# Layer 0's clamp behind the exponential with its sums on TensorE, a third bank for second products, and the first heads loaded during the projections

## The chip, the core and the metric

The kernel runs on one core of a Trainium2 chip. The metric is the device time of one execution in microseconds, the median of several runs. Engines are named as in the profile: PE is TensorE's matmul, PEld its weight load, DVE is VectorE, ACT is ScalarE, POOL is GpSimd, SP is the engine that issues the DMAs.

## What is computed

Eight layers on x (2 x 512 x 256), each added to its input (normalized first), with a context of 2 x 1024 x 256. The change touches four of the attentions:

```python
x = x + _L0_xattn_ref(_layernorm(x), ctx, ...)   # 16 heads of 64, rotary keys, scores clamped, softmax over 1024 keys
x = x + _L1_xattn_ref(_layernorm(x), ctx, ctx, ...)   # 16 heads of 16, sparsemax
x = x + _L2_ffn_ref(_layernorm(x), ...)   # self-attention, 16 heads of 16, softmax over 512 keys, then a mixture of experts
x = x + _L3_xattn_ref(_layernorm(x), ctx, ...)   # 16 heads of 16, softmax over 1024 keys
```

Each is `softmax(q k^T) v` (sparsemax in L1), in float32, for 2 batches of 512 queries. In the kernel and the profile, layer 0's attention is "l0a", L1's "l1", L2's feed-forward "m2", L3's attention "l3".

## The kernel before

The program runs its stages one after the other. A stage is a block in which every engine has its own list of instructions, ordered by hand, with semaphores between the engines; a block ends when all its engines are done.

**Layer 0's attention**, `rope_attention`. A "group" n is one batch and a pair of heads: 16 groups, each of 8 chunks t of 128 keys. Scores are made with keys on the partitions and both heads' 512 queries side by side, 128 x 1024 in two PSUM banks (there are two such places). In a group, PE runs for each t: `scores(t)` (L462: high and low part of q, two heads), `value_product(t - 2)` (L472), and at fixed t one of the five `project` units of the next group (L436 queries, L440 keys, L446 values) or, at t = 4, `denominators` of the last group (L480). Between them stand DVE's `clip` (L553, from PSUM to SBUF, to -11 .. 11), ACT's `exponentials` (L622, from SBUF), and POOL's running sum of the 8 chunks' exponentials (L662), whose column sums the denominators' matmuls make. `scores(t)` waits for `clip(t - 2)`, as that frees its banks. DVE's list holds, beside the clips, the low part of q (L519), the rotation of the next keys (L532 to L546) and at t = 6 `finish` of the last group: a reciprocal (L560) and a product (L563).

**Projections of the other attentions**, `project_heads`. A unit is a product of 128 x 512 (4 of q; of k 8 in l1 and l3, 4 in m2): PE (L726), ACT copies it to SBUF, DVE splits it into a high part (L756, a CAST) and a low part (L758, a subtraction), SP stores both to DRAM (L705, L707), with three buffers of each. Then 128-row blocks of v (PE L733, DVE L765 into `v_all`), which is stored by two DMAs (L710). POOL fills `v_all` at the start (L772, L774). The block ends when all stores have landed.

**Dense attention of m2 and l3**, `dense_attention`, the next block. A group n is four heads of a batch: 8 groups, of 4 chunks (m2) or 8 (l3). SP loads q (L817), k (L820, each twice for 32 of the 128 partitions) and v (L823) of groups 0 to 2 first, later ones as buffers come free; `qk_loaded` counts all five DMAs of a group. POOL fills the other half of `qa` and `ka` (L848, L849). First pairs (`first_pair`, L871; 8 a group in m2, 16 in l3) make scores with queries on the partitions, whose row maxima DVE takes (L948); `turn` (L879) transposes them, `cut` splits them in two parts, and SP places these in rows of `qa`. With them, `second` (L887) makes shifted scores with keys on the partitions, ACT the exponentials (L1004), `value_products` (L895) the outputs and, by a column of ones in v, the sums. Banks: 0 to 3 pairs, 4 and 5 second products, 6 outputs, 7 turn and denominators. PE's order in a chunk: pair, two second products, pair, two second products, then at t = 1 `denominators` of the last group (L906) and last the value products of chunk t - 1. Pairs run 12 (m2) or 20 (l3) ahead, so the last steps have none. ACT copies a group's output (L1007). At the end reciprocals (L967) are spread (L914) and multiplied in (L977), in two halves: six groups during group 7, two behind it.

```python
                if i >= 2:
                    pe.wait_ge(exp_done, i - 1)
                nc.tensor.matmul(ps[:, 4 + i % 2, :], ka[:, buf, h, t * P:(t + 1) * P], qa[:, buf, h, :],
```

Of the kernel before, what the change touches and what calls it, by code (L numbers as in the profile page):

```python
# [12 lines left out]
P = 128  # L13
# [332 lines left out]
def rope_attention(nc, name, ps, ones, q_t, ctx_t, w_dram, cos_dram, sin_dram, o_all):  # L346
# [10 lines left out]
    SCALE = DH ** -0.5  # L357
    NC_ = NK // P
# [3 lines left out]
    PROJECT_AT, DENOMINATORS_AT = (0, 1, 4, 4, 6), 4  # L362
    LOW_QUERIES_AT, ROTATE_AT, LOW_KEYS_AT, FINISH_AT = 1, (2, 4), (5, 6), 6
    HIGH_QUERIES_AT, HIGH_KEYS_AT, VALUES_AT = 0, (3, 5), (4, 6)
    with Stage(nc, name) as s:
# [58 lines left out]
        def _(pe):  # L424
# [28 lines left out]
            def scores(n, p, t):  # L453
# [5 lines left out]
                pe.wait_ge(clip_done, NC_ * n + t + 1)  # L459
# [32 lines left out]
            def step(n, b, g, p, last, after):  # L492
                for t in range(NC_):
# [19 lines left out]
        def _(dve):  # L513
# [84 lines left out]
        def _(act):  # L598
# [19 lines left out]
            def exponentials(n, t):  # L618
                act.wait_ge(clip_done, NC_ * n + t + 3)
# [34 lines left out]
        @block.gpsimd  # L654
        def _(pool):
            def step(n, b, g, p, last, after):
                pool.wait_ge(den_made, n + 1)
                for t in range(1, NC_):
                    pool.wait_ge(exp_done, NC_ * n + t + 1 + SLOTS)
                    if t > 1:  # L660
                        pool.wait_ge(summed, NC_ * n + t + SLOTS)
                    nc.gpsimd.tensor_tensor(prob_sum[:, p, :], probs[:, 0, :] if t == 1 else prob_sum[:, p, :],  # L662
                                            probs[:, t % SLOTS, :], ALU.add).then_inc(summed, 2 if t == 1 else 1)

            over_groups(pool, lambda: None, step)


def project_heads(nc, name, ps, x_t, kv_t, nk, w, bias, bv_dram, loaded, q_parts, k_parts, v_groups):
# [5 lines left out]
    with Stage(nc, name) as s:  # L674
# [14 lines left out]
        units = [(0, m, b, 0) for m in range(KC) for b in range(B)]  # L689
        units += [(1, m, b, j) for m in range(KC) for b in range(B) for j in range(nk // BANK)]  # L690
# [10 lines left out]
        def _(sp):  # L701
            sp.dma_start(bv[:, :], bv_dram.partition_broadcast(P)).then_inc(bv_loaded, 16)
            for u, (what, m, b, j) in enumerate(units):
# [3 lines left out]
                sp.dma_start(dest(what, 1, m, b, j), lo[:, u % 3, :].bitcast(F32)).then_inc(lo_stored[u % 3], 16)  # L707
            for b in range(B):
# [4 lines left out]
            sp.wait_ge(v_stored, 32)  # L713
            for j in range(3):
# [62 lines left out]
def dense_attention(nc, name, ps, ident, slot_pick, spread, nk, q_parts, k_parts, v_groups, o_all):  # L777


    G, S, BUFS = 8, 4, 3  # L780
# [9 lines left out]
    LOADS = 16 * 5  # L790
# [1902 lines left out]
```

## Time and profile before

| | us |
|---|---|
| median of 3 runs | 3883.99 (3883.28 to 3884.93) |
| the profiled execution's own time | 3882.62 |
| its span, first to last instruction | 3880.5 |
| PE busy | 2609.7 (67%) |
| DVE busy | 2520.9 (65%) |
| ACT busy | 1473.8 (38%) |
| POOL busy | 589.0 (15%) |
| mean granted clock of TensorE | 0.825 of full speed |

Of the span, layer 0's attention takes 92 to 640 us, m2's projections and attention 2817 to 2997, l3's 3317 to 3641. The shares are means over stages with different limits, so each stage is read by itself: busy time in a stretch first, then the timeline and the waits there. "Granted clock" is the TensorE clock that the throttle allowed, with 1.00 for 2.4 GHz.

### The profile page before, as it was taken

What the parts mean: (1) busy time and instruction counts of PE and PEld (TensorE: products, weight loads), DVE (VectorE), ACT (ScalarE), POOL (GpSimd) and SP (SyncE); (2) the same over time, 40 slices, a digit from 0 to 9 for tenths busy, and PEclk for the clock granted to TensorE, in tenths of its full rate; (3) what the DMA queues carried; (4) which work ended last, traced back from release to release, by engine and by line L of the source; (5) the groups of instructions that cost most, each with busy time, mean ns of one, the idle gap of its engine ahead of it and who ended that gap; (6) DMA issues with size and microseconds to landing.
All of it is one profiled execution on the core that took longest, in us unless ns stands there. A gap on an engine that the chain in (4) does not pass through costs nothing. (4 is left out here: it accounts for less than half of the span.)

```text
span 3880.5 us, 38725 instructions
## 1 busy us (share of the span) xinstructions
PE 2609.7 (67%) x11365; PEld 1661.5 (43%) x11366; DVE 2520.9 (65%) x4807; ACT 1473.8 (38%) x2226; POOL 589.0 (15%) x255
## 2 busy tenths in 40 slices
PE   2888887352433222334799994878778697699678
PEld 2443334230111111112688883555433586344367
DVE  4989885757777888774445552556555455566377
ACT  2444441214667667664222222222135122156321
POOL 0554453000000000000221210111110111200021
PEclk8999898575666566666899997899889798699889
DMA  1000000031000000000111101000041110522011
GB/s 56 13 12 9 13 8 18 16 140 44 22 23 1 22 22 22 22 1 32 49 41 49 49 8 46 1 0 0 8 135 46 33 43 19 183 50 61 18 37 35
DMA packets 46338, 136.43 MB, mean 35 GB/s; under 512 B 8568, under 2 KB 18816, under 8 KB 41600
## 3 DMA queue, kind: packets, MB, share of 16 engines
q1 hardware_dynamic: 46208, 135.01, 11.7%
q8 instruction: 43, 0.70, 0.1%
q14 instruction: 87, 0.71, 0.1%
HBM read 106.28 MB, written 28.31 MB: 35 GB/s over the span
## 5 line engine op out<-in xcount | busy, mean ns | idle before, releaser
L1373 ACT ACTIVATE l1a_over_s<-l1a_sc_s,l1a_ntau_s 128x1024 bf16<-128x1024 f32 x272 | 312.2, 1148 | 149.1 <-DVEq L1401 141.1
L1199 PE MATMUL ps<-ident,l1a_worst_s 128*1 128x128 f32 x8 | 3.0, 370 | 484.4 <-DVEq L1460 484.4
L1692 PE MATMUL ps<-m1e_x_part_s,m1e_up_part_s 128*128 128x512 f32 x1296 | 297.9, 391 | 22.0 <-POOL m1e_up_part_s L1788 15.9
L1254 DVE MAX8 l1a_cand_s<-ps 128x8 f32<-128x128 f32 x1024 | 218.6, 284 | 136.4 <-PE ps L1159 130.4
L1692 PEld LDWEIGHTS ps<-m1e_x_part_s,m1e_up_part_s 128*128 128x128 f32 x1296 | 243.8, 189 | 74.0 <-issue 23.7
L662 POOL TENSOR_TENSOR l0a_prob_sum_s<-l0a_prob_sum_s,l0a_probs_s 128x1024 f32<-128x1024 f32 x96 | 233.3, 2431 | 229.3 <-ACT l0a_probs_s L622 224.4
L622 ACT ACTIVATE l0a_probs_s<-l0a_clipped_s 128x1024 f32<-128x1024 f32 x128 | 135.5, 1058 | 308.6 <-DVE l0a_clipped_s L553 307.6
L1159 PE MATMUL ps<-l1a_ka_s,l1a_qa_s 128*128 128x512 f32 x256 | 146.4, 591 | 109.8 <-ACT l1a_sc_s L1325 89.6
L1325 ACT ACTIVATE l1a_sc_s<-ps 128x512 f32<-128x512 f32 x256 | 153.0, 598 | 171.8 <-DVE l1a_cand_s L1254 171.8
L1199 PEld LDWEIGHTS ps<-ident,l1a_worst_s 128*1 128x1 f32 x8 | 0.6, 79 | 491.2 <-issue 428.4
L948 DVE TENSOR_REDUCE l3a_shift_s<-ps 128x1 f32<-128x1024 f32 x128 | 151.3, 1220 | 86.9 <-PE ps L871 86.6
L1735 ACT ACTIVATE m1e_act_out_s<-ps 128x512 f32<-128x512 f32 x108 | 64.6, 598 | 346.7 <-PE ps L1692 346.7
L1004 ACT ACTIVATE l3a_probs_s<-ps 128x512 f32<-128x512 f32 x256 | 139.1, 595 | 116.9 <-PE ps L887 109.9
L462 PE MATMUL ps<-l0a_q_hi_s,l0a_k_parts_s 128*128 128x512 f32 x256 | 126.2, 493 | 76.9 <-DVE l0a_clipped_s L553 74.5
L553 DVE TENSOR_SCALAR l0a_clipped_s<-ps 128x1024 f32<-128x1024 f32 x128 | 153.6, 1220 | 27.0 <-PE ps L462 25.6
L1777 DVE SCALAR_TENSOR_TENSOR x_rows<-ps,m_cw,x_rows 128x256 f32<-128x256 f32 x216 | 91.8, 479 | 109.3 <-PE ps L1706 109.3
L1706 PE MATMUL ps<-m1e_down_part_s,m1e_h_part_s 128*128 128x256 f32 x1296 | 157.8, 284 | 3.6 <-PE ps L1692 3.6
L1706 PEld LDWEIGHTS ps<-m1e_down_part_s,m1e_h_part_s 128*128 128x128 f32 x1296 | 156.0, 192 | 7.4 <-issue 7.4
L1159 PEld LDWEIGHTS ps<-l1a_ka_s,l1a_qa_s 128*128 128x128 f32 x256 | 58.0, 233 | 232.1 <-DVE l1a_cand_s L1254 146.2
L1444 DVE TENSOR_SCALAR_CACHE_REDUCE l1a_over_s<-l1a_sc_s,l1a_tau_s 128x1024 bf16<-128x1024 f32 x128 | 154.2, 1274 | 1.3 <-DVE l1a_ntau_s L1414 1.3
L472 PE MATMUL ps<-l0a_probs_s,l0a_v_s 128*64 128x512 f32 x512 | 150.6, 670 | 5.6 <-ACT l0a_probs_s L622 4.0
L1764 DVE TENSOR_TENSOR m1e_h_s<-m1e_act_out_s,ps 128x512 f32<-128x512 f32 x108 | 74.2, 687 | 111.8 <-ACT m1e_act_out_s L1735 110.6
(516 smaller groups left out, 5978.3 us busy)
## 6 DMA issues: line engine op xcount, KB each, us to landing
m1ew_up_s<-m_up SPq DMA_DIRECT2D x9, 1536.0 KB, 6.5
l1a_ka_s<-l_k_parts SPq DMA_DIRECT2D x16, 512.0 KB, 7.7
l3a_ka_s<-l_k_parts SPq DMA_DIRECT2D x16, 512.0 KB, 8.2
m1ew_down_s<-m_down SPq DMA_DIRECT2D x9, 768.0 KB, 4.2
l0a_w_s<-l_w SPq DMA_DIRECT2D x16, 384.0 KB, 2.9
m3ew_up_s<-m_up SPq DMA_DIRECT2D x6, 768.0 KB, 4.1
l_v_groups<-l1p_v_all_s SPq DMA_DIRECT2D x2, 2048.0 KB, 7.1
l1a_qa_s<-l_q_parts SPq DMA_DIRECT2D x16, 256.0 KB, 5.9
```

What stands on the lines that cost most here:

```text
L472: ins = nc.tensor.matmul(ps[64 * h:64 * h + 64, 6, :], v[:, p, t, 64 * h:64 * h + 64], probs[:, t % SLOTS, h * NQ:(h + 1) * NQ], start=(t ...
L553: nc.vector.tensor_scalar(clipped[:, t % SLOTS, :], ps[:, 2 * (t % 2):2 * (t % 2) + 2, :].rearrange("p a n -> p (a n)"), 11.0, -11.0, ALU. ...
L662: nc.gpsimd.tensor_tensor(prob_sum[:, p, :], probs[:, 0, :] if t == 1 else prob_sum[:, p, :], probs[:, t % SLOTS, :], ALU.add).then_inc(su ...
L948: nc.vector.reduce_max(shift[:, n % 2, rows * k:rows * k + rows], ps[:, 2 * (i % 2):2 * (i % 2) + 2, :].rearrange("p (r j) n -> p r (j n)" ...
L1004: nc.scalar.activation(probs[:, t % 2 * S + h, :], ps[:, 4 + i % 2, :], ACT.Exp).then_inc(exp_done, 1)
L1159: nc.tensor.matmul(ps[:, f % 2, :], qa[:, buf, h, t * P:(t + 1) * P], ka[:, buf, h, j * BANK:(j + 1) * BANK], start=True, stop=True).then_ ...
L1254: ins = nc.vector.max(T["cand"][:, r, 8 * (c + j * 4):8 * (c + j * 4) + 8], ps[:, f % 2, c * P:(c + 1) * P])
L1325: nc.scalar.activation(T["sc"][:, r, j * BANK:(j + 1) * BANK], ps[:, f % 2, :], ACT.Copy).then_inc(rows_kept, 1)
L1373: nc.scalar.activation(T["over"][:, :], T["sc"][:, r, :], ACT.Relu, bias=T["ntau"][:, r:r + 1], accum_out=T["total"][:, r:r + 1]).then_inc ...
L1444: own.done(nc.vector.tensor_scalar(T["over2"][:, r % 2, :], T["sc"][:, r, :], tau[:, r:r + 1], 0.0, ALU.is_gt, ALU.add, accum_out=count[:, ...
L1692: ins = nc.tensor.matmul(ps[:, 2 * (u % 2) + way, :], up_parts[a][:, k, way, c, :], x_parts[b][:, k, half * BANK:(half + 1) * BANK], start ...
L1706: ins = nc.tensor.matmul(ps[:, 4 + n % 4, 0:D], h_parts[a][:, e * chunks + c, t * P:(t + 1) * P], down_parts[b][:, e * chunks + c, :], sta ...
```

## The change

Layer 0: ACT takes the exponential straight from PSUM; DVE clips the exponentials in place, between exp(-11) and exp(11), in SBUF; the scores of chunk t wait for the exponential of t - 2, the value product for the clip. `clipped`, `prob_sum`, POOL's loop and `denominators` are gone. Behind each value product two matmuls with ones make the sums in bank 7; ACT copies that bank to SBUF (`den`), where the reciprocal reads it.

Dense attention: second products have banks 4 to 6 and wait for the exponential of three before; outputs move to bank 7. The turn and the denominators take places in the ring of banks 0 to 3 (`pair_place`, `turn_place`); the first turn comes after 18 (10 in m2) pairs. The denominators of six groups come together in group 7 at t = 0, the spreads at t = 1 to 3, the last two together at the end. v has its own semaphore, which value products wait for.

Projections: the tiles `qa`, `ka`, `v` belong to a new class, `HeadTiles`, and live from the projections on. POOL fills them behind `v_all`. The units come batch by batch. Behind the unit stores SP waits for the first batch's stores to land and issues q and k loads of groups 0 to 2, then the v stores, then (both landed) the v loads. l1 takes only the new order of units.

```diff
@@ rope_attention
-                pe.wait_ge(clip_done, NC_ * n + t + 1)
+                pe.wait_ge(exp_done, NC_ * n + t + 1)
...
-                pe.wait_ge(exp_done, NC_ * n + t + 1 + SLOTS)
+                    pe.wait_ge(den_copied, n + 1)
+                pe.wait_ge(clip_done, NC_ * n + t + 1 + SLOTS)
...
+                for h in range(2):
+                    ins = nc.tensor.matmul(ps[64 * h:64 * h + 64, 7, :], ones[:, 0:64],
                                            probs[:, t % SLOTS, h * NQ:(h + 1) * NQ], start=(t == 0), stop=(t == NC_ - 1))
...
-                dve.wait_ge(scored, NC_ * n + t + 1)
-                dve.wait_ge(exp_done, NC_ * n + t + 1)
-                nc.vector.tensor_scalar(
-                    clipped[:, t % SLOTS, :], ps[:, 2 * (t % 2):2 * (t % 2) + 2, :].rearrange("p a n -> p (a n)"),
-                    11.0, -11.0, ALU.min, ALU.max).then_inc(clip_done, 1)
+                dve.wait_ge(exp_done, NC_ * n + t + 3)
+                nc.vector.tensor_scalar(probs[:, t % SLOTS, :], probs[:, t % SLOTS, :], HIGHEST, LOWEST,
+                                        ALU.min, ALU.max).then_inc(clip_done, 1)
...
-                nc.vector.reciprocal(rden[:, :], ps[:, 7, :]).then_inc(rden_ready, 1)
+                nc.vector.reciprocal(rden[:, :], den[:, :]).then_inc(rden_ready, 1)
...
-                act.wait_ge(summed, NC_ * n + t + 1)
-                nc.scalar.activation(probs[:, t % SLOTS, :], clipped[:, t % SLOTS, :], ACT.Exp).then_inc(exp_done, 1)
+                nc.scalar.activation(probs[:, t % SLOTS, :],
+                                     ps[:, 2 * (t % 2):2 * (t % 2) + 2, :].rearrange("p a n -> p (a n)"),
+                                     ACT.Exp).then_inc(exp_done, 1)
...
+                nc.scalar.activation(den[:, :], ps[:, 7, :], ACT.Copy).then_inc(den_copied, 1)
@@ class HeadTiles
+    def fill(self, pool):
+        for buf in range(self.BUFS):
+            pool.memset(self.qa[64:128, buf, :, :].bitcast(F32), 0.0).then_inc(self.filled, 1)
+            pool.memset(self.ka[64:128, buf, :, :].bitcast(F32), 1.0).then_inc(self.filled, 1)
@@ project_heads
-        units = [(0, m, b, 0) for m in range(KC) for b in range(B)]
-        units += [(1, m, b, j) for m in range(KC) for b in range(B) for j in range(nk // BANK)]
+        units = [(what, m, b, j) for b in range(B) for m in range(KC)
+                 for what, j in [(0, 0)] + [(1, j) for j in range(nk // BANK)]]
...
+            if tiles is not None:
+                for j in range(3):
+                    sp.wait_ge(hi_stored[j], 16 * len(range(j, U // 2, 3)))
+                    sp.wait_ge(lo_stored[j], 16 * len(range(j, U // 2, 3)))
+                for n in range(tiles.BUFS):
+                    tiles.load_qk(sp, n)
             for b in range(B):
                 sp.wait_ge(v_ready, (b + 1) * TV // B)
...
             sp.wait_ge(v_stored, 32)
+            if tiles is not None:
+                for n in range(tiles.BUFS):
+                    tiles.load_v(sp, n)
...
+                pool.wait_ge(v_cleared, 2)
+                tiles.fill(pool)
@@ dense_attention
-                if i >= 2:
-                    pe.wait_ge(exp_done, i - 1)
-                nc.tensor.matmul(ps[:, 4 + i % 2, :], ka[:, buf, h, t * P:(t + 1) * P], qa[:, buf, h, :],
+                if i >= 3:
+                    pe.wait_ge(exp_done, i - 2)
+                nc.tensor.matmul(ps[:, 4 + i % 3, :], ka[:, buf, h, t * P:(t + 1) * P], qa[:, buf, h, :],
...
-                    if t == 1 and n > 0:
-                        denominators(n - 1)
                     if t == TURN_AT and n < G - 1:
                         turn(n + 1)
-                    if n == G - 1 and t < 3:
-                        spread_pair(t)
+                    if n == G - 1 and t == 0:
+                        denominators(0)
+                    if n == G - 1 and 1 <= t <= 3:
+                        spread_pair(t - 1)
```

How the lists of the engines stand before and after, at three places.

PE in layer 0, in the middle of a group: t = 4 and the chunk after it, before.

```order
L462 MATMUL ps<-l0a_q_lo_s,l0a_k_parts_s 128x512
L470 REGISTER_ALU
L472 MATMUL ps<-l0a_probs_s,l0a_v_s 64x512 x2
L431 REGISTER_ALU
L440 MATMUL ps<-l_c_t,l0a_w_s 128x512 x2
L433 REGISTER_ALU
L446 MATMUL ps<-l0a_w_s,l_c_t 128x128 x8
L480 MATMUL ps<-l0a_prob_sum_s,ones 64x512 x2
L462 MATMUL ps<-l0a_q_hi_s,l0a_k_parts_s 128x512
```

And with the change, two chunks:

```order
L471 MATMUL ps<-l0a_probs_s,l0a_v_s 64x512 x2
L474 MATMUL ps<-l0a_probs_s,ones 64x512 x2
L457 REGISTER_ALU
L460 MATMUL ps<-l0a_q_hi_s,l0a_k_parts_s 128x512
L460 MATMUL ps<-l0a_q_lo_s,l0a_k_parts_s 128x512
L460 MATMUL ps<-l0a_q_hi_s,l0a_k_parts_s 128x512
L460 MATMUL ps<-l0a_q_lo_s,l0a_k_parts_s 128x512
L469 REGISTER_ALU
L471 MATMUL ps<-l0a_probs_s,l0a_v_s 64x512 x2
L474 MATMUL ps<-l0a_probs_s,ones 64x512 x2
```

The two matmuls with ones stood once a group (L480); now they stand behind every value product (L474).

SP in l3, from the last unit store to the first pairs' loads, before (l3p is the projections, l3a the attention; the branches are the change of block).

```order
L707 DMA l_k_parts<-l3p_lo_s 32x4x512
L710 DMA l_v_groups<-l3p_v_all_s 128x4x1024 x2
L38 UNCONDITIONAL_BRANCH
L812 UNCONDITIONAL_BRANCH
L817 DMA l3a_qa_s<-l_q_parts 32x1x2048
L820 DMA l3a_ka_s<-l_k_parts 32x4096
```

And with the change (l3h are the tiles of `HeadTiles`; the q and k rows come six times each):

```order
L721 DMA l_k_parts<-l3p_lo_s 32x4x512
L669 DMA l3h_qa_s<-l_q_parts 32x1x2048
L672 DMA l3h_ka_s<-l_k_parts 32x4096
...
L730 DMA l_v_groups<-l3p_v_all_s 128x4x1024 x2
L678 DMA l3h_v_s<-l_v_groups 128x1024 x3
L38 UNCONDITIONAL_BRANCH
L847 UNCONDITIONAL_BRANCH
```

The q and k loads have moved out of the attention's block, ahead of the v stores.

POOL in l3, before.

```order
L772 MEMSET l3p_v_all_s 128x8192
L774 MEMSET l3p_v_all_s 128x256
L38 UNCONDITIONAL_BRANCH
L845 UNCONDITIONAL_BRANCH
L848 MEMSET l3a_qa_s 64x2048
L849 MEMSET l3a_ka_s 64x4096
```

And with the change (the pair of fills stands three times):

```order
L795 MEMSET l3p_v_all_s 128x8192
L797 MEMSET l3p_v_all_s 128x256
L663 MEMSET l3h_qa_s 64x2048
L664 MEMSET l3h_ka_s 64x4096
...
L38 UNCONDITIONAL_BRANCH
L866 UNCONDITIONAL_BRANCH
L868 MEMSET l3a_rden_parts_s 64x512
```

The six fills have moved from the attention's block into the projections', right behind the fills of `v_all`.

## Rows read from the trace of the kernel before

Times are microseconds. A timeline row has its start, its length, engine, line, operation, out<-in, how many instructions it holds and, in brackets, the idle time before it and what ended that. A row of rows 1 has the stretch, its length, the busy time of PE, PEld, DVE, ACT and POOL, the granted clock, the DMA share and GB/s.

**Rows 1.** Busy time by stretch: layer 0, l3's chunks, l3's last group.
```profile
124.00:597.00 473.00, 405.50 (x1550) 190.33 (x1551) 426.13 (x414) 201.37 (x263) 232.79 (x96) 0.92 0.03 10
3402.00:3632.00 230.00, 225.34 (x1005) 97.50 (x1009) 139.40 (x131) 143.16 (x263) 9.02 (x5) 0.99 0.20 47
3605.30:3632.90 27.60, 23.87 (x104) 7.53 (x104) 4.00 (x7) 17.86 (x33) 0.00 (x0) 1.00 0.00 1
```

**Rows 2.** Timeline of PE, layer 0: the stalls of two groups.
```profile
331.43 0.79 PE L462 MATMUL ps<-l0a_q_hi_s,l0a_k_parts_s 128*128 128x512 f32 x1 [5.28 <-DVE l0a_clipped_s L553]
...
608.15 0.80 PE L462 MATMUL ps<-l0a_q_hi_s,l0a_k_parts_s 128*128 128x512 f32 x1 [7.24 <-DVE l0a_clipped_s L553]
```

**Rows 3.** Timeline of PE, layer 0, undisturbed stretch.
```profile
341.02 0.50 PE L462 MATMUL ps<-l0a_q_hi_s,l0a_k_parts_s 128*128 128x512 f32 x1
...
342.15 1.08 PE L472 MATMUL ps<-l0a_probs_s,l0a_v_s 128*64 128x512 f32 x4
343.15 1.98 PE L440 MATMUL ps<-l_c_t,l0a_w_s 128*128 128x512 f32 x4
344.98 1.95 PE L446 MATMUL ps<-l0a_w_s,l_c_t 128*128 128x128 f32 x16
346.85 1.08 PE L480 MATMUL ps<-l0a_prob_sum_s,ones 128*64 128x512 f32 x4
```

**Rows 4.** PE timeline near layer 0's end; group of L553; operation of L2072.
```profile
625.84 1.94 PE L472 MATMUL ps<-l0a_probs_s,l0a_v_s 128*64 128x512 f32 x8
...
L553 DVE TENSOR_SCALAR l0a_clipped_s<-ps 128x1024 f32<-128x1024 f32 x128 | 153.6, 1220 | 27.0 <-PE ps L462 25.6
...
L2072 DVE TENSOR_SCALAR f_tmp_s<-f_tmp_s x8: 693/693/695, 775.6 to 793.7; 128x1024 f32<-128x1024 f32 x8
```

**Rows 5.** Waits of l3's chunks (total, times, longest); timeline of PE there.
```profile
PEld ps L887 <- ACT l3a_probs_s L1004: 57.0, 146, 1.0
...
3465.29 0.61 PE L906 MATMUL ps<-l_o_all,slot_pick 128*24 128x512 f32 x1
...
3467.11 0.73 PE L871 MATMUL ps<-l3a_ka_s,l3a_qa_s 128*128 128x512 f32 x2
3467.69 0.62 PE L887 MATMUL ps<-l3a_qa_s,l3a_ka_s 128*128 128x512 f32 x2
3468.15 0.62 PE L871 MATMUL ps<-l3a_ka_s,l3a_qa_s 128*128 128x512 f32 x2
...
3469.68 1.07 PE L895 MATMUL ps<-l3a_probs_s,l3a_v_s 128*32 128x512 f32 x8
3470.68 0.74 PE L871 MATMUL ps<-l3a_ka_s,l3a_qa_s 128*128 128x512 f32 x2
```

**Rows 6.** Timelines of SP and PE at the start of m2 and l3.
```profile
2833.43 0.52 SPq L707 DMA_DIRECT2D m_k_parts<-m2p_lo_s  x1
...
2853.01 2.08 PE L871 MATMUL ps<-m2a_ka_s,m2a_qa_s 128*128 128x512 f32 x4 [14.62 <-DMA m2a_v_s<-m_v_groups]
...
3341.97 0.52 SPq L707 DMA_DIRECT2D l_k_parts<-l3p_lo_s  x1
...
3373.43 0.79 PE L871 MATMUL ps<-l3a_ka_s,l3a_qa_s 128*128 128x512 f32 x1 [19.59 <-DMA l3a_v_s<-l_v_groups]
```

**Rows 7.** DMA issues (KB, landing) in 3369:3370.5, 3347:3355; operation L750; POOL's timeline, l3.
```profile
l3a_v_s<-l_v_groups SPq DMA_DIRECT2D x1, 512.0 KB, 20.7
...
l_v_groups<-l3p_v_all_s SPq DMA_DIRECT2D x2, 2048.0 KB, 6.6
...
L750 DVE TENSOR_SCALAR l3w_bias_s<-l3w_bias_s x1: 6909/6909/6909, 3317.1 to 3317.1; 128x2 f32<-128x2 f32 x1
...
3317.04 6.93 POOL L772 MEMSET l3p_v_all_s<- 128x8192 f32 x1 [62.09 <-POOLq L38]
...
3361.31 1.80 POOL L848 MEMSET l3a_qa_s<- 64x2048 f32 x1 [36.73 <-POOLq L38]
3363.06 3.51 POOL L849 MEMSET l3a_ka_s<- 64x4096 f32 x1
```

More of the change, by code:

```diff
@@ L357, in rope_attention @@
     SCALE = DH ** -0.5
+    HIGHEST, LOWEST = float(np.exp(11.0)), float(np.exp(-11.0))
     NC_ = NK // P
@@ L652, in _ @@
             over_groups(act, first, step)
[L654 to L665, printed above, removed]
@@ L800, in dense_attention @@
         rden_parts = s.sb("rden_parts", [P, NQ], F32R)
-        filled, zeroed = s.sem("filled"), s.sem("zeroed")
-        qk_loaded = [s.sem(f"qk_loaded{j}") for j in range(BUFS)]
+        zeroed = s.sem("zeroed")
         pair_made, pair_used = s.sem("pair_made"), s.sem("pair_used")
@@ L846, in _ @@
         def _(pool):
-            for buf in range(BUFS):
-                pool.memset(qa[64:128, buf, :, :].bitcast(F32), 0.0).then_inc(filled, 1)
-                pool.memset(ka[64:128, buf, :, :].bitcast(F32), 1.0).then_inc(filled, 1)
             pool.memset(rden_parts[64:128, :].bitcast(F32), 0.0).then_inc(zeroed, 1)
@@ L894, in value_products, with denominators @@
                 for h in range(S):
-                    ins = nc.tensor.matmul(ps[32 * h:32 * h + 32, 6, :], v[:, n % BUFS, t, h, :],
+                    ins = nc.tensor.matmul(ps[32 * h:32 * h + 32, VALUES, :], v[:, n % BUFS, t, h, :],
                                            probs[:, t % 2 * S + h, :], start=(t == 0), stop=(t == NC_ - 1))
                 ins.then_inc(pv_done, 1)
-            def denominators(n):
-                half = 0 if n < HALVES[0][1] else 1
+            def denominators(half):
                 begin, end = HALVES[half]
-                m, at = 4 * (end - begin), 28 - 4 * (n - begin)
-                pe.wait_ge(o_copied, n + 1)
-                if half == 1 and n == begin:
-                    pe.wait_ge(rden_ready, 1)
-                nc.tensor.matmul(ps[64:64 + m, 7, :], slot_pick[:, at:at + m], o_all[:, n, :],
-                                 start=(n == begin), stop=(n == end - 1)).then_inc(den_made, 1)
+                m, at = 4 * (end - begin), LAST + 4 * half
+                pe.wait_ge(o_copied, end)
+                pe.wait_ge(pair_used, at - 1)
+                for n in range(begin, end):
+                    pick = 28 - 4 * (n - begin)
+                    ins = nc.tensor.matmul(ps[64:64 + m, 2 * (at % 2), :], slot_pick[:, pick:pick + m], o_all[:, n, :],
+                                           start=(n == begin), stop=(n == end - 1))
+                ins.then_inc(den_made, 1)
             def spread_pair(i):
                 half = 0 if i < 3 else 1
+                at = LAST + 1 + half + i
                 pe.wait_ge(rden_lo, half + 1)
-                pe.wait_ge(pair_used, ALL + i - 1)
+                pe.wait_ge(pair_used, at - 1)
                 for j in range(2):
-                    ins = nc.tensor.matmul(ps[:, 2 * (i % 2) + j, :], spread[64:128, 2 * i + j - HALVES[half][0], :],
+                    ins = nc.tensor.matmul(ps[:, 2 * (at % 2) + j, :], spread[64:128, 2 * i + j - HALVES[half][0], :],
                                            rden_parts[64:128, :], start=True, stop=True)
                 ins.then_inc(pair_made, 1)
-            for i in range(EARLY):
+            for i in range(PAIRS + 2):
                 first_pair(i)
             turn(0)
+            for i in range(PAIRS + 2, EARLY):
+                first_pair(i)
             for n in range(G):
@@ L936, in _ @@
                 value_products(n, NC_ - 1)
-            denominators(G - 1)
+            denominators(1)
             spread_pair(3)
@@ L963, in reciprocals @@
                 hi, lo = slice(64, 64 + 4 * (end - begin)), slice(96, 96 + 4 * (end - begin))
-                dve.wait_ge(den_made, end)
+                dve.wait_ge(den_made, half + 1)
                 if half == 0:
                     dve.wait_ge(zeroed, 1)
-                nc.vector.reciprocal(rden[hi, :], ps[hi, 7, :]).then_inc(rden_ready, 1)
+                nc.vector.reciprocal(rden[hi, :], ps[hi, 2 * ((LAST + 4 * half) % 2), :]).then_inc(rden_ready, 1)
                 dve.wait_ge(rden_ready, half + 1)
+                nc.vector.sem_inc(pair_used, 1)
                 nc.vector.tensor_copy(rden_parts[hi, :], rden[hi, :]).then_inc(rden_hi, 1)
```

133 lines of the change are left out of this document (74 added, 59 removed).

## The prediction

> **What bounds the kernel now.** I first read the busy time of two stretches [rows 1]. In layer 0 (124 to 597 us) DVE is busy 426 of 473 us, PE 405 and the granted clock is 0.92. In l3's attention (3402 to 3632) PE is busy 225 of 230 at clock 0.99: a PE that never rests keeps its full clock there.
>
> Next I read the timeline of PE in layer 0. Each head pair ("group", 16 of them, 8 key chunks each) has one stall, behind DVE's clip, 5 to 7 us long [rows 2]; the rows after it are long ones (0.79 us for a first score product where the undisturbed stretch has 0.50 [rows 2, 3]). So the clock drops to its lower level (1.2 GHz) behind each stall. The two stalls shown lie eight groups apart: (608.15 - 331.43) / 8 = 34.59 us a group. The work of a group at full clock comes from an undisturbed stretch [rows 3]: scores 341.02 to 342.15 = 1.13 us, values 342.15 to 343.15 = 1.00, so 2.13 a chunk; a projection unit of 512 columns 343.15 to 344.98 = 1.83; a unit of values 344.98 to 346.85 = 1.87; the denominators 1.08. Together 8 x 2.13 + 3 x 1.83 + 2 x 1.87 + 1.08 = 27.4. The remaining 7.2 us are the stall and the low clock behind it. DVE sets the pace: clips of 1.22 us [rows 4], a reciprocal, and its other work.
>
> In the dense attentions (m2, l3) I read the timeline of PE and the waits. A chunk of l3 takes 3470.68 - 3467.11 = 3.57 us: four couples of products and a block of values of 1.00. Within it PE's weight loads for second products (L887) wait for ACT's exponentials, 57 us in 146 pieces, since only two banks hold second products [rows 5]. ACT and DVE themselves are busy 143 and 139 us of 230 there [rows 1], some 2.2 us a chunk. Last I read how m2 and l3 begin: ahead of the first pair PE waits 14.6 and 19.6 us for the loads [rows 6].
>
> **The change, part by part.**
>
> *Layer 0: sums.* 128 chunks gain two matmuls in column halves (four passes). Their price is in the trace: two value blocks back to back (eight passes) take 1.94 us, one 1.08 [rows 3, 4], so four passes more cost 0.86. Bounds: 0.86, and a whole block of 1.00 as it stands between others. I take 0.86, as the sums follow the values directly with the same moving data. A group becomes 27.4 - 1.08 + 8 x 0.86 = 33.15 us of PE work.
>
> *Layer 0: what no longer holds PE.* Scores wait for the exponential, which reads PSUM itself, and not for the clip; the clip moves to a place where only the values wait, two chunks later, and gets shorter: 1.22 from PSUM [rows 4], and 0.69 for the same shape from SBUF in another stage [rows 4]. DVE's work was 426 / 473 of 34.59 = 31.2 us a group [rows 1]; 8 x 0.53 less leaves 27. GpSimd's 112 sums (96 of them, 233 us, in that stretch) go. ACT gets one copy of 128x512 a group more, and was 43% busy [rows 1]. Reciprocal and scaling still sit between two clips, but the values lag two chunks (2 x 2.99 us) behind the scores, so I find no stall, and without a stall the clock stays up. So PE bounds the group: 33.15 for 34.59, times 14 whole groups = -20; the first and the last add little. I take **-20**; with sums at 1.00 it is 34.3, about **-4**.
>
> *l3's chunks.* A third bank lets second products run one exponential further ahead. Two products that don't wait start 3468.15 - 3467.69 = 0.46 apart from the next two, so the least for a chunk is 4 x 0.46 + 1.00 = 2.84 [rows 5]. I take 3.06 (-0.51), as the first couple behind the values needs 0.58, and a turn now stands in the ring of first pairs once a group; ACT and DVE, at 2.2, fit in. Seven of eight chunks have the pauses: -3.6 a group. The denominators' matmul, which costs 3467.11 - 3465.29 - 1.00 = 0.82 at t = 1 [rows 5], leaves groups 1 to 6: -4.4. In group 7, 27.6 us with PE busy 23.9 [rows 1], the six denominators come in a row at t = 0 (6 x 0.82 = 4.9), and a reciprocal follows that chunks must cover; against that stand 3.7 us in which PE rests: +1. The second batch at the end has one matmul more: +0.8. Sum: -3.6 - 6 x 4.4 + 1.8 = **-28**. Nothing at least (ACT's pace stays) and -43 at most (2.84 a chunk).
>
> *m2's chunks.* Four a group: -3 x 0.51 in group 0, and with the denominators -2.35 in each of 1 to 6; in group 7 half of l3's rest stands against the same batch, +3, and +0.8 at the end: **-12**. Nothing at least. A first cut that comes one reduction sooner, the order of l1's units, and the v loads (issued last, but needed only after all first pairs of group 0) I cost at nothing: each lies beside the longer wait below.
>
> *The earlier loads.* Twelve loads of the first three groups' q and k now go on SP's queue behind the unit stores and ahead of the two v stores; the projections' end still waits for both v stores, and first pairs can only start after that end. Where the sum of before stands: the last unit store is issued at 3341.97, POOL begins the next block at 3361.31, first pair 3373.43 [rows 6, 7]. The queue serves in order: the last of fifteen loads, 512 KB, lands 20.7 us behind its issue at about 3369.8, where a store of 2048 KB alone takes 6.6 [rows 7]. So the fifteen take from 3361.3 to 3390.5, 29 us, and the twelve about 24. The v stores follow them: 2 x 6.6 us. From 3342 this gives 3342 + 24 + 13 = 3379, and the first pair some 3380 instead of 3373.4: **+6.7**, although the pair itself no longer waits for its loads. In m2, with two thirds and half of the bytes, 2833.4 + 16 + 7 = 2857, first pair 2858 for 2853.0 [rows 6]: **+5**.
>
> *The fills.* Six memsets move from the attention block (where DVE idles) into the unit phase: 3 x (1.80 + 3.51) = 15.9 us in l3, 6 x 1.80 = 10.8 in m2 [rows 7]. A DVE operation on two elements a row took 6.91 us while a memset of 6.93 us ran beside it [rows 7]: one kept the other out. Each unit needs two DVE operations from SBUF to SBUF, and the stores, and so the loads, follow them. I bound the delay by nothing and by the whole 15.9 and 10.8, and take three quarters in l3, **+12**, and a little over half in m2, **+6**, since units already wait for stores at times.
> By the Trainium skill (SBUF — State Buffer, section "SBUF: two separate sides") the shared port is an exclusive lock, for DVE operations in a two-port mode, and for those with two SBUF inputs only against a GpSimd operation that reads SBUF. A memset reads none, so by that rule the second operation of a unit would pass freely and the delays would be an estimated 10 and 5, 3 us less than my sum; no row of before shows a two-input operation beside a memset.
>
> **Sum**: -20 - 28 - 12 + 6.7 + 12 + 5 + 6 = -30 against the profiled execution's 3882.6, so 3852.3; that execution lies 1.4 below the median of 3884.0, so I predict **3854**.
>
> **Rivals.**
> - *The fills cost nothing* (20%): DVE's unit operations run beside the memsets, as the queue of stores may be the real pace. For: units do pause for stores and ACT. Against: the 6.91 us row. Then 3854 - 18 = **3836**.
> - *The sums cost a full block* (14%): 1.00 instead of 0.86, PE at the old pace in layer 0: 3854 + 16 = **3870**.
> - *DVE stalls layer 0 again* (10%, the slower side): clip 7 waits behind reciprocal and scaling in DVE's order; if that reaches the value product, PE stalls and its clock drops as today. With today's stall of 5.28 us [rows 2] and the rest of the 7.2 at low clock in 15 groups, on top of 33.15 us of work, it is +108: **3962**. For: the order of DVE's list is unchanged. Against: two chunks of slack. From 30 / 15 = 2.0 us a group on, the whole change is a loss.
> - *The third bank gives nothing, as ACT remains the bound* (5%): 3854 + 34 = **3888**, no change. Against: ACT's work is 2.2 us in a chunk of 3.57.
>
> **How the numbers follow.** My forecast gets 51%. The range takes in the first two rivals and the bounds of the fills (down by 18, up by 9 in all): **3831 to 3874**. A measurement of this kernel can tell about 0.2%, 7.8 us, from no change. Faster by more: forecast, first and second rival, 0.85 in all; within: the fourth, 0.05; slower: the third, 0.10.
>
> **What would show it.** Layer 0's group near 33.2 us with no PE wait on the clip and no long rows; a sum block adding 0.86 to each value block; l3's chunk near 3.06; l3's first pair near 3392 less what layer 0 and m2 gave, measured from the projections' first memset (3317.0 [rows 7]; 75 us behind it, 56.4 before); CASTs in the unit phase that last as long as a memset. A layer 0 group above 34.6, or a first pair that comes no later than before, would prove the sum wrong.

## The result

| | us |
|---|---|
| before, median of 5 runs | 3883.28 (3879.98 to 3884.93) |
| with the change, median of 5 runs | 3866.5 (3859.48 to 3869.77) |
| ratio | 0.9956, 95% interval 0.9943 to 0.9969 |
| predicted | 3854, range 3831 to 3874 |
| the change's profiled execution, its span | 3863.3 |

The change is 17 us faster, a little over half of the 30 that were forecast. The two traces say where it went. Each stage is measured from the projections' first memset (the start of m2 or l3), so that what happened before it drops out:

| | before | change | difference | predicted |
|---|---|---|---|---|
| l1's first memset (all up to there: layer 0) | 831.04 | 808.67 | -22.4 | -20 |
| m2, start to first pair | 35.5 | 45.3 | +9.8 | +11 |
| m2, first pair to last output copy | 142.6 | 143.3 | +0.8 | -12 |
| l3, start to first pair | 56.4 | 71.65 | +15.3 | +18.7 |
| l3, first pair to last output copy | 259.5 | 236.2 | -23.3 | -28 |
| sum | | | -19.8 | -30 |

The other +2.6 up to the spans' -17.2 lies in the stages between and behind: +1.5 from l1 to m2's start, -0.2 from m2's last output copy to l3's start, +1.4 behind l3's last copy. (The predicted -12 and -28 each hold +0.8 for what lies behind the last copy.) m2 and l3 together come out at +2.6 as well: layer 0 gives the whole gain.

**Layer 0.** Busy time of the same stretch as [rows 1] (columns as there):

```profile
124.00:597.00 473.00, 470.58 (x2004) 216.70 (x2004) 325.30 (x423) 218.08 (x286) 0.00 (x0) 1.00 0.03 10
```

PE is busy 470.6 of 473 us (405.5 before) at clock 1.00 (0.92), DVE 325 (426), POOL not at all. PE's timeline, one value block, the sums behind it, the next chunk's scores, to be held against [rows 3, 4]:

```profile
341.65 1.08 PE L471 MATMUL ps<-l0a_probs_s,l0a_v_s 128*64 128x512 f32 x4
342.56 1.03 PE L474 MATMUL ps<-l0a_probs_s,ones 128*64 128x512 f32 x4
343.51 0.50 PE L460 MATMUL ps<-l0a_q_hi_s,l0a_k_parts_s 128*128 128x512 f32 x1
```

From 341.65 to 343.51 values and sums take 1.86 us, where values alone took 1.00: the sums cost 0.86. Two reciprocals of DVE, six groups apart:

```profile
182.87 3.35 DVE L549 RECIPROCAL l0a_rden_s<-l0a_den_s 128x512 f32<-128x512 f32 x1
...
381.04 3.35 DVE L549 RECIPROCAL l0a_rden_s<-l0a_den_s 128x512 f32<-128x512 f32 x1
```

(381.04 - 182.87) / 6 = 33.03 us a group, for 34.59 [rows 2]; 33.15 was predicted.

**l3's chunks.** PE's timeline, as [rows 5]:

```profile
3441.62 0.74 PE L890 MATMUL ps<-l3h_ka_s,l3h_qa_s 128*128 128x512 f32 x2
3442.20 0.63 PE L906 MATMUL ps<-l3h_qa_s,l3h_ka_s 128*128 128x512 f32 x2
3442.66 0.62 PE L890 MATMUL ps<-l3h_ka_s,l3h_qa_s 128*128 128x512 f32 x2
3443.12 0.65 PE L906 MATMUL ps<-l3h_qa_s,l3h_ka_s 128*128 128x512 f32 x2
3443.70 1.06 PE L916 MATMUL ps<-l3a_probs_s,l3h_v_s 128*32 128x512 f32 x8
3444.70 0.72 PE L890 MATMUL ps<-l3h_ka_s,l3h_qa_s 128*128 128x512 f32 x2
```

A chunk is 3444.70 - 3441.62 = 3.08 us for 3.57; the couples of products (two pairs, or two second products) now start 0.46 or 0.58 apart. Groups 1 to 5 take 24.98 instead of 29.15.

**m2's groups.** Two of them by window, then PE's timeline in the first of the two, and the sum of that wait over all groups (total, times, longest):

```profile
2871.70:2888.15 16.45, 14.18 (x66) 6.64 (x67) 9.80 (x10) 9.06 (x17) 1.80 (x1) 0.90 0.37 82
2888.15:2903.14 14.99, 12.73 (x66) 6.33 (x67) 9.80 (x10) 8.97 (x18) 1.80 (x1) 1.00 0.39 89
```

```profile
2875.87 1.06 PE L916 MATMUL ps<-m2a_probs_s,m2h_v_s 128*32 128x512 f32 x8
2879.20 0.73 PE L890 MATMUL ps<-m2h_ka_s,m2h_qa_s 128*128 128x512 f32 x2 [2.27 <-DMA m2h_ka_s<-m_k_parts]
...
2882.04 1.94 PE L916 MATMUL ps<-m2a_probs_s,m2h_v_s 128*32 128x512 f32 x8
```

```profile
PE ps L890 <- DMA m2h_ka_s<-m_k_parts: 10.9, 5, 2.3
```

Five times, once a group, PE waits for the next buffer's k, 2.27 us in the first window, and in three of the five groups the clock falls behind that wait (0.90 in the first window; a value block of 1.94 where 1.06 stands in the row at 2875.87; 1.00 in the second). The loads that this waits for were issued at 2871.69, when the buffer came free: 7.5 us from release to use. The groups take 14.8 to 16.5 us, for 15.9 to 16.2 before. In the kernel before the same wait stood in these five groups, shorter: 5.6 us in all, 1.23 at most, with the granted clock at 1.00 in each of the five. The longest:

```profile
2909.93 0.73 PE L871 MATMUL ps<-m2a_ka_s,m2a_qa_s 128*128 128x512 f32 x2 [1.23 <-DMA m2a_v_s<-m_v_groups]
```

(It is named after the v load there, as one semaphore counted all five loads of a group.)

**The last group.** Windows of group 7 in m2 and l3, and PE's timeline in l3:

```profile
2962.36:2985.26 22.90, 18.96 (x66) 6.13 (x66) 8.31 (x9) 8.76 (x17) 0.00 (x0) 0.85 0.00 1
3579.17:3614.33 35.16, 30.58 (x114) 9.91 (x114) 8.31 (x9) 17.03 (x34) 0.00 (x0) 0.85 0.00 1
```

```profile
3580.74 5.33 PE L927 MATMUL ps<-l_o_all,slot_pick 128*24 128x512 f32 x12
3586.00 0.98 PE L906 MATMUL ps<-l3h_qa_s,l3h_ka_s 128*128 128x512 f32 x3
...
3590.80 1.22 PE L937 MATMUL ps<-l3a_rden_parts_s,spread 64*128 64x512 f32 x2 [3.11 <-DVE l3a_rden_parts_s L1000]
3591.95 1.93 PE L916 MATMUL ps<-l3a_probs_s,l3h_v_s 128*32 128x512 f32 x8
3593.82 2.28 PE L906 MATMUL ps<-l3h_qa_s,l3h_ka_s 128*128 128x512 f32 x4
```

35.16 us for 27.6 [rows 1] in l3, 22.90 for 15.29 in m2. The six denominators take 5.3 us (12 matmuls from 3580.74), then PE waits 3.11 us for the reciprocal's parts, and behind that wait blocks are long (1.93, 2.28 for four second products) and the group's clock is 0.85.

**The start of l3.** POOL's fills, then DVE's unit operations beside them:

```profile
3315.85 3.79 POOL L664 MEMSET l3h_ka_s<- 64x4096 f32 x1
3319.58 2.08 POOL L663 MEMSET l3h_qa_s<- 64x2048 f32 x1
```

```profile
3316.22 0.69 DVE L781 TENSOR_TENSOR l3p_lo_s<-l3p_full_s,l3p_hi_s 128x512 fp32r<-128x512 f32 x1
3316.83 3.09 DVE L779 CAST l3p_hi_s<-l3p_full_s 128x512 fp32r<-128x512 f32 x1
3319.95 0.69 DVE L781 TENSOR_TENSOR l3p_lo_s<-l3p_full_s,l3p_hi_s 128x512 fp32r<-128x512 f32 x1
3320.56 1.38 DVE L779 CAST l3p_hi_s<-l3p_full_s 128x512 fp32r<-128x512 f32 x1
```

The CAST (0.43 before) comes through only when the memset that ran when it came ends (3315.85 + 3.79 = 3319.64; the CAST ends at 3319.92), so it lasts 3.09 or 1.38 us; the subtraction (L781) passes in 0.69 whatever POOL does. The last unit store goes out 33.5 us after the start, for 24.9 before. SP's issues, the landing of the v stores, and PE's first pair:

```profile
3340.00 0.52 SPq L721 DMA_DIRECT2D l_k_parts<-l3p_lo_s  x1
3340.76 0.59 SPq L669 DMA_DIRECT2D l3h_qa_s<-l_q_parts  x1
...
3348.10 5.89 SPq L730 DMA_DIRECT2D l_v_groups<-l3p_v_all_s  x2
...
l_v_groups<-l3p_v_all_s SPq DMA_DIRECT2D x2, 2048.0 KB, 22.7
...
3378.15 2.04 PE L890 MATMUL ps<-l3h_ka_s,l3h_qa_s 128*128 128x512 f32 x4 [25.02 <-PEq L38]
```

The v stores land 22.7 us behind their issue (6.6 in [rows 7]), since the twelve loads ahead of them have to pass first; first pairs wait 25 us, not for their own loads any more but for the block's end (PEq L38).

### The profile page after: what moved, and what is told of

It reads as the page before. It is cut to its first block and busy times, and to the rows that moved or that the text cites. A ratio compares the mean times of both kernels' runs of the same rounds, so it can differ in the third digit from the quotient of the medians.

```text
span 3863.3 us, 39157 instructions
## 1 busy us (share of the span) xinstructions
PE 2639.0 (68%) x11814; PEld 1688.4 (44%) x11814; DVE 2407.8 (62%) x4807; ACT 1475.5 (38%) x2242; POOL 320.4 (8%) x143
## 5 line engine op out<-in xcount | busy, mean ns | idle before, releaser
L1722 PE MATMUL ps<-m1e_x_part_s,m1e_up_part_s 128*128 128x512 f32 x1296 | 299.1, 392 | 22.0 <-POOL m1e_up_part_s L1818 15.9
L543 DVE TENSOR_SCALAR l0a_probs_s<-l0a_probs_s 128x1024 f32<-128x1024 f32 x128 | 88.5, 691 | 150.3 <-ACT l0a_probs_s L610 149.9
L610 ACT ACTIVATE l0a_probs_s<-ps 128x1024 f32<-128x1024 f32 x128 | 131.1, 1024 | 104.5 <-PE ps L460 103.3
L1433 DVE SCALAR_TENSOR_TENSOR l1a_over_s<-l1a_sc_s,l1a_tau_s,l1a_zero_s 128x1024 bf16<-128x1024 f32 x112 | 136.4, 1282 | 3.3 <-DVE l1a_ntau_s L1463 2.0
L471 PE MATMUL ps<-l0a_probs_s,l0a_v_s 128*64 128x512 f32 x512 | 138.0, 617 | 0.3 <-ACT l0a_den_s L618 0.3
L1370 ACT ACTIVATE l1a_probs_s<-ps 128x1024 f32<-128x1024 f32 x128 | 129.7, 1020 | 10.6 <-PE ps L1208 10.6
```

The source lines that it names most:

```text
L610: nc.scalar.activation(probs[:, t % SLOTS, :], ps[:, 2 * (t % 2):2 * (t % 2) + 2, :].rearrange("p a n -> p (a n)"), ACT.Exp).then_inc(exp_ ...
L1433: own.done(nc.vector.scalar_tensor_tensor(T["over2"][:, r % 2, :], T["sc"][:, r, :], tau[:, r:r + 1], T["zero"][:, :], ALU.subtract, ALU.m ...
L1722: ins = nc.tensor.matmul(ps[:, 2 * (u % 2) + way, :], up_parts[a][:, k, way, c, :], x_parts[b][:, k, half * BANK:(half + 1) * BANK], start ...
```

## The experiments

**Layer 0's part alone**: `rope_attention` of the change in the kernel before.

```diff
@@ the kernel before
-def rope_attention   (before's)
+def rope_attention   (the change's)
```

> Layer 0's part alone, all else as before. Theory (PE alone sets layer 0's pace at 33.15 us a group, and the trace of the change shows l1's projections starting 22 us sooner): 22 us less than before, about 3861, groups of 33.1 to 33.2 us, no wait of PE on the clip. Rival (the 22 us belong in part to other stages, or the sums cost a full block of 1.00): about 3873 and groups near 34.3.

Measured 3862.2 us, 0.9946 of before (0.9929 to 0.9963); groups of 33.03 us, no wait of PE on the clip, and the out-projection starts at 621.2 (645.8 before). The theory holds for the groups, and l1's first memset comes 23.4 us earlier. The whole is 18.9 us shorter, not 22: from l1's first memset to m2's this kernel took 1991.2 us for 1986.4, in stages that the edit does not touch.

**The rest alone**: the change with layer 0 as before.

```diff
@@ the change
-def rope_attention   (the change's)
+def rope_attention   (before's)
```

> The dense attention and the early loads alone, with layer 0 as before. Theory (by the trace, m2 loses 10.6 us up to its last output copy, l3 gains 8, the ends lose 1): 3 to 5 us more than before, about 3887. Rival (the parts help each other, or the stage sums mislead): 10 or more us less than before.

Measured 3884.6, 1.0012 of before (1.0003 to 1.0022). The theory holds, at the lower end: third bank, sums in one batch and early loads together are no gain, and a slight loss.

**Sums left on POOL.**

```diff
@@ rope_attention of the change, in the kernel before
-                for h in range(2):
-                    ins = nc.tensor.matmul(ps[64 * h:64 * h + 64, 7, :], ones[:, 0:64],
-                                           probs[:, t % SLOTS, h * NQ:(h + 1) * NQ], start=(t == 0), stop=(t == NC_ - 1))
...
+                    pool.wait_ge(clip_done, NC_ * n + t + 1 + SLOTS)
+                    nc.gpsimd.tensor_tensor(prob_sum[:, p, :], probs[:, 0, :] if t == 1 else prob_sum[:, p, :],
+                                            probs[:, t % SLOTS, :], ALU.add).then_inc(summed, 2 if t == 1 else 1)
```

> Layer 0 with the clamp behind the exponential, but the sums still on POOL as before (POOL waits for the clip); all else as before. Theory A (POOL's additions do not disturb DVE's clips in SBUF): PE has 27.4 us of work a group and DVE about 27, groups of 28 to 30 us, 70 to 100 us less than before. Theory B (an addition of two SBUF tiles, 2.43 us, and a clip from SBUF to SBUF keep each other out, as the memset kept a DVE operation out for 6.9 us): clips last well over 1.22 us, groups of 33 us or more, 0 to 25 us less than before, or more than before. By the Trainium skill (SBUF - State Buffer, section "SBUF: two separate sides") the shared port is an exclusive lock between such operations, which is theory B.

Measured 3869.5, 0.9966 of before (0.9954 to 0.9979). The groups of operations in that kernel (least, median, longest ns), its wait, and two reciprocals five groups apart:

```profile
L552 DVE TENSOR_SCALAR l0a_probs_s<-l0a_probs_s x128: 679/693/2845, 93.9 to 622.0; 128x1024 f32<-128x1024 f32 x128
...
L546 DVE TENSOR_TENSOR l0a_k_parts_s<-l0a_k_rot_s,l0a_k_parts_s x62: 684/686/2777, 89.4 to 593.1; 64x512 fp32r<-64x512 f32 x62
...
PE ps L472 <- DVE l0a_probs_s L552: 42.4, 11, 4.0
...
186.23 3.36 DVE L558 RECIPROCAL l0a_rden_s<-ps 128x512 f32<-128x512 f32 x1
...
356.89 3.36 DVE L558 RECIPROCAL l0a_rden_s<-ps 128x512 f32<-128x512 f32 x1
```

Groups of (356.89 - 186.23) / 5 = 34.13 us: theory B. A clip lasts up to 2.85 us, and the low-keys subtraction, which has two SBUF inputs, up to 2.78. In the change, with POOL idle, the same subtraction stays at 0.69:

```profile
L537 DVE TENSOR_TENSOR l0a_k_parts_s<-l0a_k_rot_s,l0a_k_parts_s x61: 684/686/689, 89.9 to 578.7; 64x512 fp32r<-64x512 f32 x61
```

In the kernel before, POOL's sums had already drawn this subtraction out, to a mean of 1438 ns (194 to 582 us):

```profile
L546 DVE TENSOR_TENSOR l0a_k_parts_s<-l0a_k_rot_s,l0a_k_parts_s 64x512 fp32r<-64x512 f32 x44 | 63.3, 1438 | 1.0
```

So the clamp behind the exponential alone gains 0.5 us a group, and with the sums' move to PE it is 1.56. PE pays 8 x 0.86 - 1.08 = 5.8 us for the sums, less than the 34.13 - 27.4 = 6.7 of stall and low clock that the kernel with POOL's sums still has. Whether the sums' move would have been enough without the clamp's, no run shows.

**Two banks for second products.**

```diff
@@ dense_attention
-                if i >= 3:
-                    pe.wait_ge(exp_done, i - 2)
-                nc.tensor.matmul(ps[:, 4 + i % 3, :], ka[:, buf, h, t * P:(t + 1) * P], qa[:, buf, h, :],
+                if i >= 2:
+                    pe.wait_ge(exp_done, i - 1)
+                nc.tensor.matmul(ps[:, 4 + i % 2, :], ka[:, buf, h, t * P:(t + 1) * P], qa[:, buf, h, :],
```

> The whole change, but second products use two banks again (the third stays empty). Theory (the third bank is what shortened l3's chunks): chunks of about 3.5 us, l3's groups back from 24.98 to 28 or more, l3 20 to 25 us longer, m2 0 to 8 us longer since its groups wait for loads, in all about 3890 to 3900. Rival (the denominators' matmuls that left the chunks gave the gain): l3's groups stay below 26 and the time within 8 us of the change's 3866.5.

Measured 3897.8, 1.0043 of before (1.0026 to 1.0060). l3's groups take 28.30 us. PE's timeline there:

```profile
3482.11 0.73 PE L890 MATMUL ps<-l3h_ka_s,l3h_qa_s 128*128 128x512 f32 x2
...
3483.14 0.62 PE L890 MATMUL ps<-l3h_ka_s,l3h_qa_s 128*128 128x512 f32 x2
3483.76 0.98 PE L906 MATMUL ps<-l3h_qa_s,l3h_ka_s 128*128 128x512 f32 x2
3484.67 1.07 PE L916 MATMUL ps<-l3a_probs_s,l3h_v_s 128*32 128x512 f32 x8
3485.66 0.72 PE L890 MATMUL ps<-l3h_ka_s,l3h_qa_s 128*128 128x512 f32 x2
```

The chunk is 3.55 us again, and the last two couples start 0.62 and 0.91 us before what follows them, where the change has 0.46 and 0.58. The theory holds: of the 4.17 us that a group of l3 gained, the bank gives 3.32. The other 0.85 is by subtraction, and near the 0.82 of the denominators' matmul that left the group.

**Fills behind the units.**

```diff
@@ project_heads, POOL
                 pool.wait_ge(v_cleared, 2)
+                pool.wait_ge(lo_ready, U)
                 tiles.fill(pool)
```

> The whole change, but POOL fills the first heads' tiles only when all units are split (it waits for the last low part). Theory (the fills kept DVE's CASTs out, and the unit stores and the loads behind them came later): CASTs all 0.43 us; first pair 8 us sooner after l3's start (71.65 to about 63) and 3 sooner after m2's (45.35 to about 42); 11 us less than the change, about 3856. Rival (the v stores behind the loads set the end of the projections, the units have slack): under 4 us less.

Measured 3852.1, 0.9926 of before (0.9909 to 0.9942). DVE's first unit and PE's first pair in l3 (whose start is at 3297.39):

```profile
3305.10 0.43 DVE L779 CAST l3p_hi_s<-l3p_full_s 128x512 fp32r<-128x512 f32 x1 [0.76 <-ACT l3p_full_s L767]
3305.56 0.69 DVE L781 TENSOR_TENSOR l3p_lo_s<-l3p_full_s,l3p_hi_s 128x512 fp32r<-128x512 f32 x1
...
3360.34 2.04 PE L891 MATMUL ps<-l3h_ka_s,l3h_qa_s 128*128 128x512 f32 x4 [25.97 <-PEq L38]
```

CASTs are 0.43 us again; first pairs come 62.95 us after l3's start and 41.85 after m2's. The theory holds: the fills beside the units cost 8.7 us in l3 and 3.5 in m2.

**v stores ahead of the loads.**

```diff
@@ project_heads, SP
-                for n in range(tiles.BUFS):
-                    tiles.load_qk(sp, n)
             for b in range(B):
                 sp.wait_ge(v_ready, (b + 1) * TV // B)
...
+                for n in range(tiles.BUFS):
+                    tiles.load_qk(sp, n)
             sp.wait_ge(v_stored, 32)
```

> The whole change, but SP issues both v stores ahead of the twelve q and k loads. Theory (the end of the projections waits for v stores that queue behind the loads): l3's first pair about 61 us after its start instead of 71.65, m2's about 35 instead of 45.35, 20 us less than the change, about 3846. Rival (all these bytes have to pass before the first pairs in either order): under 6 us less.

Measured 3846.0, 0.9908 of before (0.9892 to 0.9925). The v stores' landing and the first pair in l3 (start at 3295.50):

```profile
l_v_groups<-l3p_v_all_s SPq DMA_DIRECT2D x2, 2048.0 KB, 7.1
...
3357.49 2.08 PE L890 MATMUL ps<-l3h_ka_s,l3h_qa_s 128*128 128x512 f32 x4 [15.89 <-DMA l3h_ka_s<-l_k_parts]
```

The stores land in 7.1 us, and first pairs start 61.99 us after l3's start and 34.74 after m2's. The theory holds: the order of the queue cost 9.7 us in l3 and 10.6 in m2. In l3 the first pair waits for its k again and no longer for the block's end; in m2 it still waits for the block's end, 11.6 us for 22.2.

**Later spreads.**

```diff
@@ dense_attention, PE
-                    if n == G - 1 and 1 <= t <= 3:
-                        spread_pair(t - 1)
+                    if n == G - 1 and 0 <= t - SPREAD_AT < 3:
+                        spread_pair(t - SPREAD_AT)
...
+            if SPREAD_AT + 3 > NC_:
+                spread_pair(2)
             denominators(1)
```

(SPREAD_AT is 2 in m2 and 3 in l3.)

> The whole change, but in the last group the spreads of the first half come at chunks 3 to 5 in l3 (not 1 to 3) and at chunks 2, 3 and behind the last chunk in m2, so that chunks cover the reciprocal. Theory (PE's 3.1 us wait for the reciprocal and the low clock behind it are the loss of the last group beyond its six sums): l3's last group 35.16 to about 29.5, m2's 22.9 to about 18.5, 9 us less than the change, about 3857. Rival (the six sums in a row starve ACT, and this alone is the loss): under 3 us less.

Measured 3858.2, 0.9939 of before (0.9923 to 0.9956). PE's timeline in l3's last group and its window:

```profile
3580.08 5.33 PE L928 MATMUL ps<-l_o_all,slot_pick 128*24 128x512 f32 x12
3585.34 0.96 PE L907 MATMUL ps<-l3h_qa_s,l3h_ka_s 128*128 128x512 f32 x3
...
3592.17 0.74 PE L938 MATMUL ps<-l3a_rden_parts_s,spread 64*128 64x512 f32 x2
...
3578.50:3606.77 28.27, 26.34 (x114) 8.53 (x114) 8.31 (x9) 17.01 (x33) 0.00 (x0) 1.00 0.00 1
```

The wait for the reciprocal is gone and the clock stays at 1.00: 28.27 us in l3 (35.16 in the change), 17.55 in m2 (22.90). The theory holds: 6.9 of the 7.5 us by which l3's last group had grown were the wait and the clock behind it, and 5.4 of 7.6 in m2. The two groups give 12.2 us and the whole only 8.3: m2's groups 1 to 5 took 2.5 us more than in the change, as the clock fell behind four of the five waits for loads and not three; where the rest went is open.

**A shorter lead in m2.**

```diff
@@ dense_attention
-    LEAD = 4
+    LEAD = 2 if nk == 512 else 4
...
-        return i + max(0, (i - 2) // PAIRS)
+        return i + max(0, (i - LEAD + 2) // PAIRS)
...
-        return (n + 1) * PAIRS + 2 + n if n < G - 1 else ALL + n
+        return (n + 1) * PAIRS + LEAD - 2 + n if n < G - 1 else ALL + n
```

(The turn and the cut move to the same place in the ring.)

> The whole change, but in m2 first pairs run 10 ahead instead of 12, with the turn ahead of the next group's pairs in the ring, so that a group's loads have three chunks instead of two from their issue to their first use. Theory (m2's groups are bound by the 7.5 us from the release of a buffer to the landing of its loads, with the low clock behind the wait): groups 1 to 5 from 15.8 to about 13.7 us, no wait of first pairs for a DMA, 8 to 10 us less than the change, about 3857. Rival (the shorter lead makes second products wait for their cuts): no gain, or a loss.

Measured 3856.8, 0.9939 of before (0.9922 to 0.9955). Windows of two groups:

```profile
2872.97:2886.77 13.80, 12.77 (x66) 6.33 (x67) 9.89 (x10) 8.95 (x18) 1.80 (x1) 1.00 0.43 97
2886.77:2900.56 13.79, 12.76 (x66) 6.33 (x67) 9.89 (x10) 8.95 (x17) 1.80 (x1) 1.00 0.42 96
```

13.8 us each, clock 1.00, and no wait of first pairs for a load is left: the theory holds, and m2's first pair to last copy falls from 143.3 to 133.7 us.

**All four together.** The change with the last four edits: fills behind the units, v stores ahead of the loads, later spreads, the shorter lead in m2.

> The whole change with four edits together: fills behind the units, v stores ahead of the loads, later spreads, and the shorter lead in m2. Theory (the four losses lie in different places; fills and store order both move the start, and now the units' delay and the queue's are both gone): first pair about 52 us after l3's start and 32 after m2's (71.65 and 45.35 in the change), last groups about 28.5 and 17.5, m2's groups 13.8; in all 50 to 58 us less than the change's 3866.5, about 3812. Rival (the two edits of the start hide one another, as the loads now have to land behind the v stores): about 3825.

Measured 3813.7 us (3813.22 to 3816.97, 5 runs), 0.9824 of before (0.9810 to 0.9837). First pairs come 52.46 us after l3's start and 32.42 after m2's, last groups take 28.26 and 17.55, m2's groups 13.8. The theory holds: one by one the edits gave 14.4, 20.5, 8.3 and 9.7 us, 52.9 in all, and together they stand 52.8 below the change. It beats both kernels.

## Why the prediction was right or wrong

The direction and the range were right, the size was not: 17 us of 30. The time alone would not have settled it: 3866.5 is nearer to the second rival's 3870 (the sums cost a full block) than to 3854. It is the stages that tell them apart.

- **Layer 0** (-20 predicted, -22.4): the mechanism was right, and so were PE's numbers: the sums at 0.86, the group at 33.15 (33.03), the stall and the low clock gone, no new one behind reciprocal and scaling. The rivals of a full block and of a new DVE stall fell. The 2.4 more come mostly from the 0.12 a group and from the stretch ahead of the first reciprocal, 58.63 us from the first scores for 60.91. DVE's work was mis-sized: it is 325.3 / 473 x 33.03 = 22.7 us a group, not 27. I took only the clips off; in the kernel before POOL's sums had also drawn out the low-keys subtraction (1.44 us in the mean for 0.69, four a group) and the rotation's sum (1.28 for 0.69, two a group). As DVE does not bound the group, this did not move the time.
- **l3's chunks** (-28, -23.3): the chunk came out at 3.08 for 3.06, groups 1 to 6 gave 25.1 for 26.4, and group 0 gave 5.7 for 3.6. The term for group 7, +1, was mis-sized: it is +7.5. I had let the chunks cover the reciprocal, but the first spread stands one chunk behind the sums in PE's own order; one chunk left 3.11 us uncovered, and a lower clock followed. The later spreads show it: at 28.27 the group is 0.7 longer than before, near the +1.
- **m2's chunks** (-12, +0.8): this is the step that failed. I scaled l3's chunk gain to m2 and left out the wait for the next buffer's loads, which stood in m2's groups of before already. Two chunks of m2 are shorter than the 7.5 us between a buffer's release and its use two chunks later; what the chunks gained, that wait and the clock behind it took back. Groups 1 to 5, which have the wait, gained 1.4 us where my sum had 11.8; group 6, which has none, gained 2.25 of 2.35. The shorter lead shows it, 13.8 us a group, near what my sum had. The last group lost 7.6, not 3, for the same reason as l3's.
- **The earlier loads and fills** (+11 and +18.7, +9.8 and +15.3): right in sign and mechanism, a little too high. The fills cost 3.5 and 8.7 of it, where I had 6 and 12, so the rival that they cost nothing fell; the stores behind the loads explain the rest, 6.3 and 6.6 for +5 and +6.7, as their landing of 22.7 us and the swap of the order show. Here the rule of the Trainium skill (SBUF — State Buffer, section "SBUF: two separate sides") was nearer than my three quarters: a memset reads no SBUF, and the two-input subtraction passed beside it in 0.69 us each time, while the CAST waited it out. The other half of the rule, two SBUF inputs against a GpSimd operation that reads SBUF, shows in the kernel with the sums on POOL: there 0.69 us became up to 2.78.
- **The rival that the third bank gives nothing** fell with the two-bank kernel, 31 us above the change.

The remaining +2.6 between and behind the stages stays open: from l1's first memset to m2's the kernels here took from 1983 to 1991 us, though none of them changes anything there but the order of l1's units. So a few microseconds in one kernel's total can't be given a cause.

## What to carry to other kernels

A load that moves ahead on a queue moves ahead of everything else there: ask what waits for the transfers that it overtakes, above all at a block's end. Work that an idle engine can take up early (a memset) is free only beside operations that it does not keep waiting: here it held up the CASTs, and not the subtractions. And a chunk gain does not scale from a long group to a short one: first compare the shorter group with the time from a buffer's release to the landing of its next contents.

## What the runs showed of the hardware that was not expected

- A memset and a CAST took turns, one CAST to each memset, and each waited: in l3 the CASTs grew from 0.43 to 1.38, 1.98 or 3.09 us, and the memsets themselves from 1.80 to 2.08 and from 3.51 to 3.79.
- PE ran float32 matmuls for 473 us at 99.5% busy with a granted clock of 1.00. Where the clock fell in the stretches read here, PE had waited just before: 2.27 us in m2, 3.11 in the last groups, 5.28 in layer 0. It did not fall behind every such wait: behind two of m2's five (2.26 and 2.04 us) it stayed at 1.00, behind the other three (2.27, 2.13 and 2.25) it fell.
- A store of 2048 KB that lands 6.6 us after its issue alone took 22.7 us behind twelve loads of 256 and 512 KB on its queue.
